# A macaron block's FFN attention: other places for the values product and the mixes, and the rests of keys and queries behind the second maximum

## The edit

The values product and `neg_turn`'s early slot change places (place 0 and place 6); the eight mixes are spread otherwise, with two in places 1 and 7 and none in 4 and 6; ScalarE copies the first half's mixed result in place 3 instead of 4; and VectorE subtracts the rests of keys and queries (in places 3 and 5) after both parts of the head's maxima instead of between them.

```diff
-        JOB_V, JOB_TURN_1, JOB_CTX, JOB_K, JOB_NODE, JOB_Q, JOB_NONE, JOB_TURN_0 = range(8)
-        MIX_AT = ((0,), (1,), (2,), (3,), (), (4,), (5, 6), (7,))
+        JOB_NONE, JOB_TURN_1, JOB_CTX, JOB_K, JOB_NODE, JOB_Q, JOB_V, JOB_TURN_0 = range(8)
+        MIX_AT = ((0,), (1, 2), (3,), (4,), (), (5,), (), (6, 7))
+        MIXED_AT = (3, 0)
...
-                if j == 0 and runs(t, -2):
+                if j == MIXED_AT[1] and runs(t, -2):
                     st, tt, g = step.at(-2), (None if t is None else t - 2), 1
-                elif j == 4 and runs(t, -1):
+                elif j == MIXED_AT[0] and runs(t, -1):
                     st, tt, g = step.at(-1), (None if t is None else t - 1), 0
...
             def body(step, t, between=None):
                 for j in range(8):
                     maxima(step, t, j, 0)
-                    work(step, t, j)
+                    if j in (JOB_TURN_0, JOB_TURN_1):
+                        work(step, t, j)
                     maxima(step, t, j, 1)
+                    if j in (JOB_K, JOB_Q):
+                        work(step, t, j)
```

## The computation

```python
for c in range(NUM_NOD):                       # 6 cells
    q = ew[c, 0] * (nodes[in_q] @ We[eq] + be[eq])
    k = ew[c, 1] * (nodes[in_k] @ We[ek] + be[ek])
    v = ew[c, 2] * (nodes[in_v] @ We[ev] + be[ev])
    # _mha: 8 heads of 16: softmax(qh kh^T / 4) vh, then @ Wo
    o = _mha(q, k, v, Wq[c], Wk[c], Wv[c], Wo[c])
    nodes[c] = act_w[c] * o + q
out = _layernorm(nodes[NUM_NOD - 1], ln_g, ln_b)
```

## The kernel as it stood

| what | value |
|---|---|
| median of 3 runs | 4052.89 us (4047.05 to 4059.13) |
| the profiled execution | 4058.08 us, its span 4056.3 us |
| TensorE matmuls busy | 3692.9 us, 91% of the span |
| VectorE busy | 2987.4 us, 74% |
| ScalarE busy | 2654.9 us, 65% |
| GpSimd busy | 482.9 us, 12% |
| maxima (L740), 1920 of them | 1875.3 us busy |
| exponentials of the FFN (L645), 3072 | 1717.3 us busy |
| granted clock of TensorE from 300 to 1300 us (FFN) | 1.00 |

### Its profile

The page is one execution under the profiler, slowest core; times in us unless marked ns, Lnnn a source line. Parts: engine busy times, 40 slices in busy tenths (PEclk is TensorE's granted clock), DMA queues, the critical chain, the costliest instruction groups (busy, mean ns, idle before and its releaser), DMA issues. The chain is left out here.

```text
span 4056.3 us, 75739 instructions
## 1 busy us (share of the span) xinstructions
PE 3692.9 (91%) x20775; PEld 1705.9 (42%) x20775; DVE 2987.4 (74%) x4752; ACT 2654.9 (65%) x5756; POOL 482.9 (12%) x1050
## 2 busy tenths in 40 slices
PE   4999999999999994999999997899999999999996
PEld 2333333333333332666666664333333333333332
DVE  4777777777777765888888887677777777777775
ACT  1677777777777763555555554477777777777774
POOL 0000000110101001111221221000001110100101
PEclk6899999999999997999999998699999999999997
DMA  4333333333333332111111111333333333333331
GB/s 95 61 66 68 61 64 65 66 69 66 65 65 61 68 68 80 39 45 42 45 44 42 45 44 46 63 66 63 67 65 65 65 69 67 62 68 64 65 64 51
DMA packets 209137, 247.74 MB, mean 61 GB/s; under 512 B 33611, under 2 KB 116063, under 8 KB 208991
## 3 DMA queue, kind: packets, MB, share of 16 engines
q1 hardware_dynamic: 208990, 246.07, 30.0%
HBM read 49.98 MB, written 8.27 MB: 14 GB/s over the span
## 5 line engine op out<-in xcount | busy, mean ns | idle before, releaser
L740 DVE TENSOR_REDUCE ffn_neg_max<-ffn_score 128x2 f32<-128x1024 f32 (+1 forms) x1920 | 1875.3, 1005 | 573.7 <-PE ffn_score L556 559.4
L645 ACT ACTIVATE ffn_probs<-ffn_shifted 128x512 f32<-128x512 f32 x3072 | 1717.3, 595 | 577.3 <-PE ffn_shifted L572 561.6
L572 PE MATMUL ffn_shifted<-ffn_queries,ffn_keys 50*128 50x512 f32 x3072 | 1252.1, 469 | 21.8 <-ACT ffn_probs L645 17.5
L556 PE MATMUL ffn_score<-ffn_keys,ffn_queries 48*128 48x512 f32 x3072 | 1145.2, 454 | 3.3 <-DVE ffn_neg_max L740 3.3
L556 PEld LDWEIGHTS ffn_score<-ffn_keys,ffn_queries 48*128 48x128 f32 x3072 | 471.4, 189 | 872.7 <-issue 443.2
L586 PE MATMUL ffn_mix<-ffn_probs,ffn_values 128*32 128x512 f32 x6144 | 811.0, 612 | 1.3 <-ACT ffn_probs L645 0.2
L572 PEld LDWEIGHTS ffn_shifted<-ffn_queries,ffn_keys 50*128 50x128 f32 x3072 | 506.8, 187 | 144.1 <-ACT ffn_probs L645 93.7
L1358 ACT ACTIVATE a_probs<-a_score,a_neg_max 128x128 f32<-128x128 f32 (+3 forms) x512 | 264.5, 526 | 231.4 <-DVE a_neg_max L1461 231.4
L858 POOL TENSOR_TENSOR ffn_neg_parts<-ffn_neg_max,ffn_zero 128x8 fp32r<-128x8 f32 x384 | 76.7, 200 | 2582.3 <-DVE ffn_neg_max L740 2582.3
L1239 PE MATMUL a_score<-a_k_rot,a_q_rot 128*128 128x128 f32 (+3 forms) x1024 | 346.3, 454 | 7.0 <-DVE a_k_rot L1454 6.4
L1461 DVE TENSOR_REDUCE a_neg_max<-a_score 128x1 f32<-128x128 f32 (+3 forms) x512 | 220.2, 480 | 64.6 <-PE a_score L1241 64.4
(11 more groups left out here) (141 smaller groups left out, 3725.7 us busy)
## 6 DMA issues: line engine op xcount, KB each, us to landing
ffn_keys<-ffn_k_parts SPq DMA_DIRECT2D x576, 128.0 KB, 3.8
ffn_queries<-ffn_q_parts SPq DMA_DIRECT2D x576, 128.0 KB, 3.8
a_q_swap<-a_q_raw SPq DMA_DIRECT2D x256, 64.0 KB, 2.0
a_k_swap<-a_k_raw SPq DMA_DIRECT2D x256, 64.0 KB, 2.0
ffn_w_qk<-folded_weights SPq DMA_DIRECT2D x96, 129.0 KB, 2.1
ffn_w_node<-folded_weights SPq DMA_DIRECT2D x96, 128.5 KB, 3.5
ffn_w_v<-folded_weights SPq DMA_DIRECT2D x96, 64.0 KB, 3.0
ffn_queries<-ffn_neg_rows SPq DMA_DIRECT2D x384, 8.0 KB
```

The costliest lines, as they stand in the source:

```text
L556: mm = pe.matmul(score_bank[i], q[rows, j % 4, i * P:(i + 1) * P].bitcast(F32R), k[rows, j % 4, :].bitcast(F32R), start=True, stop=True)
L572: pe.matmul(shifted_bank[i % 2][:, :], k[rows, h % 4, i * P:(i + 1) * P].bitcast(F32R), q[rows, h % 4, :].bitcast(F32R), start=True, stop= ...
L645: act.activation(probs[g][:, h % 4, i, :], shifted_bank[i % 2][:, :], ACT.Exp).then_inc(exp_done, 1)
L740: dve.tensor_reduce(neg_max[u % 2][:, col + n:col + n + width], score_pair[p][:, n * S:(n + width) * S].rearrange("p (c k) -> p c k", c=wi ...
```

## On the chip

The kernel now needs 2.4% more time.

The changed kernel takes 4151.4 us (median of 4 runs, 4149.38 to 4158.68) against 4056.01 us for the kernel before (median of 4): a ratio of 1.0242, 95% interval 1.0219 to 1.0264. It is 95 us slower, about 1 us for each of the 96 steps.

What follows compares the result with a forecast made beforehand. TensorE, busy 91% of the span, was taken to set the pace in the FFNs. Terms 0.9 - 0.3 + 0.3 gave 0.9 us a step, 85 us, taken somewhat lower for overlap: 4115 us, range 4035 to 4170.

Steps and rivals of the forecast that it cites:

- place 0 would give back little: Place 0: the fourth shifted score's start, 2.2 us behind the first, stays without the values product; shortens by some 0.3 us at most.
- without a mix in place 6 ScalarE falls behind: Place 6 loses two mixes of 1.06 us that let ScalarE catch up; about 0.85 us of waiting expected.
- 0.9 us on place 1 for its second mix: Place 1: one mix moves here, so the place grows by 0.9 us.
- places 6 and 7 would together last as long as before: Places 6 and 7: together no longer or shorter than before, although one mix has gone to place 1.
- 0.3 us for places 3 and 4: Mix copy beside the key copy in place 3, key rest ahead of the node product: together add 0.3 us.
- the price of the removed wait: Place 6: removing TensorE's 1.09 us wait before its transpose would alone be worth 96 x 1.1, about 105 us.
- the discount on the sum: Whole step: somewhat less than the summed 0.9 us a step, 85 us, since such waits partly overlap.

## Afterwards

### Why the prediction was right about the direction, and where it was too small

The change put three things together: the values product (a small TensorE job) went from place 0 of a step to place 6, the eight mixes (products of the exponentials with the values) were spread otherwise, and VectorE's subtraction of the "rests" of keys and queries went behind the second maximum of its place. A step (one attention cell of one sequence) has eight places, one for each head, numbered 0 to 7; 72 of the 96 steps run in a loop, the other 24 in straight code, and place lengths are those of the loop where nothing else is said. The forecast was 4115 us, slower; the kernel took 4151.4 us, 95 us above the kernel before (ratio 1.0242, 1.0219 to 1.0264).

**The main cause.** Place 6 had one wait to give, TensorE standing 1.09 us before it could transpose the maxima, until GpSimd's split of them was done. Both the moved product and the moved rest make use of this one wait, and together they cost more than they save. The move of the product alone made the kernel slightly faster (4047.75 us, ratio 0.9977): its 1.16 us ran where TensorE had stood, and place 6 grew by only 0.23 us, while place 0 gave back 0.41. The rests moved alone changed nothing that can be measured (0.9995): place 6 lost 0.49 us, and place 4 gained 0.43, since the node product there now waits for the key rest. Product and rests moved together, with the mixes in their old places, cost 70 us (4128.07 us, ratio 1.0165). With the rests moved, place 6 grows by 1.20 us when the product comes (3.96 to 5.16 us), all of its 1.16 us: there is no idle time left to fill, and the product waits besides for the query rest, which still reads the PSUM bank that both share, so that it starts 1.15 us into place 6 instead of 0.67. Place 6 is then 0.71 us longer than before the change, where the two parts by themselves would add up to 0.26 us less.

The mixes' new places are the rest of the loss, about 25 us beside the moved rests. Without the moved rests they cost some 55 us (4103.2 us against 4047.75), so the two costs overlap and their shares depend on which part is taken away first; what holds either way is that the product's move alone costs nothing. What the new mixes cost without the product's move was not run.

**Right: place 0 would give back little.** The prediction said that the values product filled a gap that ScalarE makes (exponential, copy, exponential, and only then may TensorE's fourth shifted score start), so that place 0 would shrink by some 0.3 us at most. It shrank by 0.40 us, a little more than that, for 1.16 us of work taken away. With the copy moved behind the second exponential, nothing else, place 0 of the changed kernel fell from 3.68 to 3.33 us and the kernel from 4151.4 to 4117.21 us, which shows that ScalarE's order held it. The Trainium skill, "PSUM — Partial Sum Buffer", section "Engine vs sequencer instructions", states that ScalarE's queue is strictly first in, first out; the trace agrees, as in the changed kernel the second exponential started at 620.82, behind the copy of 620.35, though its shifted score had ended at 619.97 (start 619.58, 0.39 us).

**Right in kind, sized too large: without a mix in place 6 ScalarE falls behind.** The prediction put about 0.85 us on the wait for ScalarE in place 7, and 0.9 us on place 1 for its second mix. Place 1 grew by 0.87. Place 7 grew by 1.41 us, of which the one mix more is 0.85 (1.92 us for two mixes against 1.07 for one), so that the wait is about 0.55 us and not 0.85. Putting that mix back into place 6 saved 0.42 us a step and brought the kernel to 4119.88 us.

**Too small: places 6 and 7 would together last as long as before.** They went from 7.55 to 7.82 us. The term that the prediction put at nothing is the bank: the product's wait for the query rest, 0.42 us in the trace after. With the rests put back between the maxima, and all else as changed, places 6 and 7 take 7.34 us, 0.48 less. This missing term was in part made up for by the wait for ScalarE that was sized 0.3 us too large, so that the sum of the two places came out nearer than its terms. In straight steps the two places even became shorter, from 7.63 to 7.38.

**Too small: 0.3 us for places 3 and 4.** They took 0.43 us. The key rest alone, behind the second maximum, lengthens place 4 by 0.43 us, since the node product waits for it at the shared bank.

**Wrong: the price of the removed wait.** The prediction valued the freed second maximum, with the transpose behind the values product, at 96 x 1.1, about 105 us by itself. The part of this that was run alone, the moved rests, took 4056.5 us against 4058.44. The wait for the split went, but the transpose then waited for the query rest and the node product for the key rest. A wait that ends last hides the one that ends just before it.

**Wrong: the discount on the sum.** The prediction added up 0.9 us a step, 85 us, and took "somewhat less, since such waits partly overlap": 4115 us is about 60 above the kernel before. The loop shows 1.2 us a step and the straight steps at the change of groups 0.6. The rows that the sum rested on came from these straight steps, and there the sum was too high; in the loop it was too low: place 6 after the change is 3.31 us long there and 2.94 in straight steps. Weighted, that is 0.75 x 1.2 + 0.25 x 0.6, about 1.05 us a step or 100 us, above the sum, and the discount made the error larger.

### What to carry to other kernels

A wait can be saved only once. Where two edits attack the same wait, time each alone: here one was worth 9 us, the other nothing, and both together cost 70. Take parts away in more than one order before giving each a price: the mixes' places cost 23 us beside the moved rests and 55 without them. Before moving work out of a place, ask whether TensorE would wait there anyway for another engine's order of work, because then the place gives back little, and ask what the work will find in its new place. A job that shares a bank with its neighbours also hands on the lateness of the last reader: the query rest, moved back behind one maximum, made the next job start 0.48 us later.

### What the runs showed of the hardware that was not expected

The same step takes longer in the loop than in straight code: in the kernel before 30.1 and 29.5 us in the two bodies of the loop against 29.0 us, at the same work and a granted clock of 1.00 in both stretches (260 to 700 us, 770 to 900 us). Most of the difference lies in place 4, which lasts 4.47 and 3.92 us in the two bodies and 3.64 us in straight steps. Where the added time comes from was not tried; in one of the two bodies about 0.3 us of it stands as "issue" ahead of the node product, the job on the shared bank (2.0 us in 7 of these steps from 260 to 700 us). The regularity was unexpected too: most places repeat to within 0.02 us from step to step, so that single places, of some 3 to 5 us, tell kernels apart that differ by 0.2% in the total.
